# Nested chunk branches, three score parts and a ring of 23 tiles at the end of a graph-and-experts kernel

**Profile.** How to read it: one execution, slowest core, us unless ns; L and a number is a source line. 1 busy time by engine, 2 the same in 40 slices (tenths; PEclk the granted TensorE clock), 3 DMA queues, 4 the chain that set the end, 5 groups by cost and what they waited for, 6 DMA issues and landing times.

```text
span 2362.6 us, 32367 instructions
## 1 busy us (share of the span) xinstructions
PE 1849.7 (78%) x8909; PEld 1549.3 (66%) x8909; DVE 1024.0 (43%) x3567; ACT 1024.4 (43%) x3265; POOL 1655.4 (70%) x1684
## 2 busy tenths in 40 slices
PE   1578888888888777777999999999999898950044
PEld 0577788878878767766857777777776666740044
DVE  8556655555555655564700322322231312122275
ACT  4655666667576565402362333333332323220043
POOL 2777777777777777773777777777777777777430
PEclk7555555565555555555579999999999999985577
DMA  8933333333333333334412212212221211221657
GB/s 252 242 96 100 100 104 103 101 102 103 101 100 103 100 100 99 99 116 133 116 45 46 58 34 59 59 37 56 59 59 34 56 38 39 54 44 23 237 198 281
DMA packets 144917, 229.50 MB, mean 97 GB/s; under 512 B 42314, under 2 KB 101465, under 8 KB 144644
## 3 DMA queue, kind: packets, MB, share of 16 engines
q0 software_dynamic: 65856, 112.98, 20.1%
q1 hardware_dynamic: 78916, 114.93, 14.1%
HBM read 166.83 MB, written 60.96 MB: 96 GB/s over the span
## 4 chain that ended last, share of the span: by engine, by line
POOL 55%; issue 18%; PE 16%; DVE 4%; DMA 3%; ACT 2%; SPq 0%; DVEq 0%; POOLq 0%; ACTq 0%
POOL regC L643 28%; POOL grow L669 27%; PE bank L1590 4%; PE bank L1637 3%; PE bank L1647 2%; DMA regC<-x_d,regE 1%; PE bank L1621 1%; PE bank L1613 1%; PE bank L1686 1%; PE bank L1604 1%; ACT regA L698 1%; POOL grow L683 1%; DMA regB<-x_d 1%; PE bank L1648 1%; PE bank L1533 0%
## 5 line engine op out<-in xcount | busy, mean ns | idle before, releaser
L643 POOL DMA_INDIRECT regC<-x_d,regE x782 | 791.4, 1012 | 285.4 <-issue 232.1
L669 POOL DMA_INDIRECT grow<-node_d,srt x784 | 751.2, 958 | 238.9 <-issue 238.6
L1590 PE MATMUL bank<-regC 128*128 128x64 f32 x3128 | 672.1, 398 | 232.1 <-DMA regC<-x_d,regE 214.7
L1590 PEld LDWEIGHTS bank<-regC 128*128 128x128 f32 x3128 | 641.5, 308 | 256.3 <-DMA regC<-x_d,regE 229.1
L715 ACT ACTIVATE ol<-iof,sint 128x128 bf16<-128x128 f32 x1024 | 400.2, 391 | 61.3 <-PE bank L1501 60.1
L1157 DVE TENSOR_TENSOR regB<-regB,bank 128x128 f32 x782 | 223.2, 285 | 448.6 <-PE bank L1590 442.3
L1637 PE MATMUL bank<-regB,regC 128*128 (+2 forms) x1600 | 385.6, 393 | 32.6 <-ACT ol L829 32.0
L1647 PE MATMUL bank<-regC,ol 128*128 128x256 f32 x1568 | 386.6, 390 | 0.5 <-ACT ol L829 0.5
L829 ACT ACTIVATE ol<-bank,b1s 128x256 f32<-128x256 f32 (+1 forms) x400 | 176.5, 475 | 471.2 <-PE bank L1648 462.9
L1637 PEld LDWEIGHTS bank<-regB,regC 128*128 128x128 f32 x1600 | 298.7, 196 | 111.6 <-ACT ol L829 41.1
L1647 PEld LDWEIGHTS bank<-regC,ol 128*128 128x128 f32 x1568 | 293.7, 193 | 71.3 <-issue 31.9
(11 more groups left out here) (305 smaller groups left out, 1579.3 us busy)
## 6 DMA issues: line engine op xcount, KB each, us to landing
y_d<-regA SPq DMA_DIRECT2D x49, 512.0 KB, 3.5
regB<-y_d SPq DMA_DIRECT2D x27, 512.0 KB, 6.2
x_d<-regA SPq DMA_DIRECT2D x14, 896.0 KB, 4.2
grow<-node_d,srt POOLq DMA_INDIRECT x784, 2.4
regC<-x_d,regE POOLq DMA_INDIRECT x782
sums_d<-regA SPq DMA_DIRECT2D x32, 384.0 KB, 3.9
regA<-in_x_dram SPq DMA_DIRECT2D x12, 896.0 KB, 11.2
regC<-y_d SPq DMA_DIRECT2D x21, 512.0 KB, 6.4
```

The source lines that it names most:

```text
L643: pool.indirect_dma_start(rows[:, k % RS, :], None, x1_d, bass.IndirectOffsetOnAxis(ap=step_src[:, k:k + 1], axis=0)).then_inc(s_row[g % R ...
L669: pool.indirect_dma_start(gslot(h)[:, t, :], None, node_d, bass.IndirectOffsetOnAxis(ap=srcu[:, h * HT + t:h * HT + t + 1], axis=0)).then_ ...
L1590: ins = pe.matmul(slot(k)[:, m * WN:(m + 1) * WN], rows[:, k % RS, m * P:(m + 1) * P], onehot[:, k % OS, :], start=True, stop=True)
```

**Old kernel.**

| what | value |
|---|---|
| median of three runs | 2366.32 us |
| the profiled execution's own time | 2364.42 us |
| its span | 2362.6 us |
| TensorE, VectorE, ScalarE, GpSimd busy | 78%, 43%, 43%, 70% of the span |
| GpSimd's last gather of node rows starts | 2180.14 us |
| VectorE's last work of the last real chunk starts | 2192.06 us |
| first gather of sums for the scores | 2212.10 us |
| first and second gates ready (ScalarE's first diagonal) | 2264.93 and 2316.14 us |
| pace of a tile on TensorE, steady | 2.16 us |
| load of the last tile (`x2_d` part), issued at 2341.06 us, issue to use | 14.8 us |
| moved by the transfer engines from 2210 us to the end | 39.09 MB, mean 256 GB/s |

**Reference program.**

```python
# x [6250,256]; 1st layer: 100000 weighted edges, 2nd layer: 131072 edges; 4 experts, 4 heads
support = layernorm(x) @ octonion(weight)
x = x + tanh(batchnorm(segment_sum(edge_weight[:,None]*support[src], dst)))
z = layernorm(x)
h = (z @ W_gat).reshape(N, 4, 4); src, dst = edges + self loops
e = leaky_relu(a_src[src] + a_dst[dst]); ee = exp(e - segment_max(e, dst)[dst])
agg = segment_sum(h[src] * ee / (segment_sum(ee, dst) + 1e-16)[dst], dst) + b_gat
scores = (layernorm(agg)*ln_gamma + ln_beta).reshape(N, 4, 4).mean(1)     # per expert
w = softmax(top2(scores))
out = x + sum_e gate_e(w) * (gelu(z @ W1[e] + b1[e]) @ W2[e] + b2[e])
```

**Patch.** Four things. The branches of the chunks are nested, with one else-body that makes good all the turns left. GpSimd's gather of `frow` waits for the stores of real chunks only, by two counts that VectorE works out (`lcw`); a fill of `sums_d` with zeros is added early, and each store of sums waits for the one before it in its buffer. The scores are made in three parts (14, 17, 18 tiles); of the tiles, 32 are summed by TensorE and 17 by VectorE, and ScalarE serves the next part's score between its diagonals. The ring has 23 tiles, seven of them in `regA`; the first 16 are loaded before the store of turn 23.

```diff
-        fin = [regA[:, i * NT * HE:(i + 1) * NT * HE] for i in range(6)]
-        f4 = [regA[:, 6 * NT * HE + i * NT * H:6 * NT * HE + (i + 1) * NT * H] for i in range(16)]
+        fin = [regA[:, i * NT * HE:(i + 1) * NT * HE] for i in range(2)]
+        f4 = [regA[:, 2 * NT * HE + i * NT * H:2 * NT * HE + (i + 1) * NT * H] for i in range(5)]
+        YA = 2 * NT * HE + 5 * NT * H
         YB = NT * D // ((NE + 1) * D)
-        YR = YB + RC // ((NE + 1) * D)
-        PARTS = ((0, NT // 4 * 2), (NT // 4 * 2, NT))
+        YC = YB + RC // ((NE + 1) * D)
+        YR = YC + (NT * D - YA) // ((NE + 1) * D)
+        PARTS = ((0, 14), (14, 31), (31, NT))
+        BY_DVE = ((12, 13), (29, 30), (*range(31, 43), NT - 1))
+        BY_PE = tuple(tuple(n for n in range(n0, n1) if n not in own) for (n0, n1), own in zip(PARTS, BY_DVE))
...
+            sp.dma_start(sums_d[0:E2, :].rearrange("(p t) w -> p (t w)", p=P).rearrange("p (q z) -> p q z", z=P),
+                         every(zero[:, 0:P], RUN * W // P)).then_inc(s_adz, 16)
...
-            def store_sums(t, hf):
+            def store_sums(t, hf, before=None):
                 sp.wait_ge(s_lc, t + 1)
+                sp.sem_inc(s_begun, 1)
+                sp.wait_ge(s_lcd[hf], 16 * (t // 2 + 1) if before is None else before)
+                sp.sem_inc(s_begun, 1)
                 sp.dma_start(sums_d[0:E2, :].rearrange("(p t) w -> p t w", p=P)[:, bass.ds(t * CH, CH), :],
                              lc[:, hf, :, :]).then_inc(s_lcd[hf], 16)
...
-            for t in range(FT - LAG, TURNS):
+            for t in range(FT - LAG, FT - 1):
                 store_sums(t, t % 2)
             sp.wait_ge(s_yd[0], 16 * (FT + 2))
             sp.wait_ge(s_yd[1], 16 * (FT + 1))
+            for n in range(YC):
+                load_tile(n)
+            for t in range(FT - 1, TURNS):
+                store_sums(t, t % 2)
+            for a in s_lcd:
+                sp.wait_ge(a, 16 * (TURNS // 2 + 1))
             sp.wait_ge(s_fixed, 16)
...
-            LEAD = 4
+            LEAD = 2
...
-            for s in s_lcd:
-                pool.wait_ge(s, 16 * (TURNS // 2 + 1))
+            pool.wait_ge(s_lcw, 1)
+            made = [pool.value_load(lcw[0:1, a:a + 1], min_val=16, max_val=16 * (TURNS // 2 + 1)) for a in range(2)]
+            for a in range(2):
+                pool.wait_ge(s_lcd[a], made[a])
+                pool.sem_inc(s_begun, 1)
             pool.indirect_dma_start(frow[:, :], None, sums_d, bass.IndirectOffsetOnAxis(ap=fidx[:, :], axis=0)).then_inc(s_frow, 16)
...
+            def weights(q):
+                n0, n1 = PARTS[q]
                 hs = slice(n0 * H, n1 * H)
                 act.wait_ge(s_ma, 2 * q + 1)
                 act.activation(f4[2][:, hs], f4[2][:, hs], ACT.Exp)
                 act.activation(f4[3][:, hs], f4[3][:, hs], ACT.Exp).then_inc(s_mx, 1)
+                yield
                 act.wait_ge(s_sqv, q + 1)
                 act.activation(t49[:, 0, n0:n1], t49[:, 0, n0:n1], ACT.Sqrt, bias=eps[:, :], scale=1.0).then_inc(s_sqa, 1)
+                yield
                 act.wait_ge(s_ma, 2 * q + 2)
                 act.activation(f4[2][:, hs], f4[2][:, hs], ACT.Exp).then_inc(s_mx, 1)
+                yield
+            for _ in weights(0):
+                pass
+            for q in range(len(PARTS)):
                 act.wait_ge(s_gate, q + 1)
+                coming = weights(q + 1) if q + 1 < len(PARTS) else iter(())
+                for i, n in enumerate(BY_PE[q]):
+                    if i in (3, 6, 9):
+                        next(coming, None)
                     diagonals(n)
+                    if PE_ALL.index(n):
+                        sum_copy(PE_ALL[PE_ALL.index(n) - 1])
...
-            def chunk_or_none(t):
+            def chunks(t):
                 before_n = v.n
                 with dve.If(gathered > t * CH):
                     chunk(t)
+                    if t + 1 < TURNS:
+                        chunks(t + 1)
                 with dve.Else():
-                    dve.sem_inc(s_v, v.n - before_n)
-                    dve.sem_inc(s_sc, 1)
-                    dve.sem_inc(s_lc, 1)
-            for t in range(TURNS):
-                chunk_or_none(t)
+                    for _ in range(t, TURNS):
+                        dve.sem_inc(s_v, (v.n - before_n) // (TURNS - t))
+                    dve.sem_inc(s_sc, TURNS - t)
+                    dve.sem_inc(s_lc, TURNS - t)
+            chunks(0)
...
-            def combine(n0, n1):
-                for a in range(n0, n1, 4):
-                    pair = range(a, min(a + 4, n1), 2)
+            def combine(own):
+                for a in range(0, len(own), 2):
+                    pair = own[a:a + 2]
...
-                combine(n0, n1)
+                combine(BY_DVE[q])
```

More of the change, by code:

```diff
@@ L316, in gnn_moe @@
         lastk = sb("lastk", [P, 1])
+        lcw = sb("lcw", [P, 2], i32)
         sidx = sb("sidx", [P, NT], u32)
@@ L364, in grown, with summed @@
             return s_grow[r], (h // GR + 1) * (16 * HT)
-        fin = [regA[:, i * NT * HE:(i + 1) * NT * HE] for i in range(6)]
-        f4 = [regA[:, 6 * NT * HE + i * NT * H:6 * NT * HE + (i + 1) * NT * H] for i in range(16)]
-        assert 6 * NT * HE + 16 * NT * H <= NT * D
+        fin = [regA[:, i * NT * HE:(i + 1) * NT * HE] for i in range(2)]
+        f4 = [regA[:, 2 * NT * HE + i * NT * H:2 * NT * HE + (i + 1) * NT * H] for i in range(5)]
+        YA = 2 * NT * HE + 5 * NT * H
         YB = NT * D // ((NE + 1) * D)
-        YR = YB + RC // ((NE + 1) * D)
-        PARTS = ((0, NT // 4 * 2), (NT // 4 * 2, NT))
+        YC = YB + RC // ((NE + 1) * D)
[3 more added lines that the diff above has]
+        BY_PE = tuple(tuple(n for n in range(n0, n1) if n not in own) for (n0, n1), own in zip(PARTS, BY_DVE))
+        DVE_ALL = [n for own in BY_DVE for n in own]
+        PE_ALL = [n for own in BY_PE for n in own]
+        def summed(n):
+            return (s_cmb, DVE_ALL.index(n) + 1) if n in DVE_ALL else (s_cmbp, PE_ALL.index(n) + 1)
         def gate(n):
@@ L381, in ring @@
         def ring(b):
-            reg, k = (regB, b) if b < YB else (regC, b - YB)
-            return reg[:, k * (NE + 1) * D:(k + 1) * (NE + 1) * D].rearrange("p (e d) -> p e d", e=NE + 1)
+            reg, at = (regB, b) if b < YB else (regC, b - YB) if b < YC else (regA[:, YA:], b - YC)
+            return reg[:, at * (NE + 1) * D:(at + 1) * (NE + 1) * D].rearrange("p (e d) -> p e d", e=NE + 1)
         bank = [ctx.enter_context(nc.psum_tensor(f"bank{i}", [P, 512], f32)) for i in range(8)]
@@ L446, in gnn_moe @@
                              "s_fst", "s_fixed")]
-        s_esum = [sem("s_esum0"), sem("s_esum1")]
+        s_esum = [sem(f"s_esum{q}") for q in range(3)]
+        s_lcw = sem("s_lcw")
         s_dis, s_uns, s_gnn, s_ham = [sem(n) for n in ("s_dis", "s_uns", "s_gnn", "s_ham")]
@@ L569, in _ @@
             AHEAD = 4
+            sp.wait_ge(s_adz, 16 * 3)
             for t in range(LAG, AHEAD):
@@ L575, in _, with load_tile @@
                     store_y(i * 2 + hf)
-                    store_sums(i * 2 + (hf - LAG), (hf - LAG) % 2)
+                    store_sums(i * 2 + (hf - LAG), (hf - LAG) % 2, i * 16)
             sp.wait_ge(s_yo, (2 * FT + 1) * NE + 2)
             sp.dma_start(y_d[FT * TB:FT * TB + P, :, :], yo[:, 0, :, :]).then_inc(s_yd[0], 16)
-            for t in range(FT - LAG, TURNS):
+            def load_tile(n):
+                b, m = n % YR, (P if n < NT - 1 else LAST)
+                sp.dma_start(ring(b)[0:m, 0:NE, :], y_d[n * P:n * P + m, :, :]).then_inc(s_yl[b], 16)
+                sp.dma_start(ring(b)[0:m, NE, :], x2_d[n * P:n * P + m, :]).then_inc(s_yl[b], 16)
+            for t in range(FT - LAG, FT - 1):
                 store_sums(t, t % 2)
@@ L585, in store_out @@
                 m = P if k < NT - 1 else LAST
-                sp.wait_ge(s_cmbp if k % 2 else s_cmb, k // 2 + 1)
+                sp.wait_ge(*summed(k))
                 sp.dma_start(out[k * P:k * P + m, :], ring(k % YR)[0:m, NE, :]).then_inc(s_out[k % OB], 16)
-            LEAD = 4
+            LEAD = 2
             stored = 0
-            for n in range(NT):
-                b, m = n % YR, (P if n < NT - 1 else LAST)
+            for n in range(YC, NT):
                 if n >= YR:
@@ L597, in _ @@
                     sp.wait_ge(s_out[(n - YR) % OB], 16 * ((n - YR) // OB + 1))
-                sp.dma_start(ring(b)[0:m, 0:NE, :], y_d[n * P:n * P + m, :, :]).then_inc(s_yl[b], 16)
-                sp.dma_start(ring(b)[0:m, NE, :], x2_d[n * P:n * P + m, :]).then_inc(s_yl[b], 16)
+                load_tile(n)
             for k in range(stored, NT):
@@ L648, in _ @@
             pool.iota(icol, pattern=[[1, RUN]], base=0, channel_multiplier=0).then_inc(s_icol, 1)
-            pool.wait_ge(s_adz, 16 * 2)
+            pool.wait_ge(s_adz, 16 * 3)
             pool.wait_ge(s_seidx, 1)
@@ L877, in diagonals @@
             def diagonals(n):
-                j = n // 2
```

(52 more changed lines are left out.)

**Outcome.** The kernel now needs 0.5% less time.

The changed kernel takes 2355.13 us (median of five runs, 2353.31 to 2358.97) against 2366.32 us before (2365.35 to 2370.8); the ratio is 0.995 with a 95% interval of 0.9933 to 0.9966. It is 11.2 us faster; 26 us were forecast, and the time lies above the forecast range of 2330 to 2352 us.

What follows compares the result with a forecast made beforehand. GpSimd's row gathers bound most of the span, then one chain from last chunk to last output; empty turns, earlier gate and earlier last load cut the span from 2362.6 to 2336 us. Predicted time 2340 us, range 2330 to 2352.

Steps and rivals of the forecast that it cites:

- the first gate: Weights of the first score part, cut from 24 to 14 tiles: ready at about 2247 us instead of 2265.
- the issue of the last load: Start of the last tile's load once tile 25 is out: about 2315 us, landing near 2330.
- the last load holds the end: The last tile's load took 15 us and held the end at 2355.91 us; started earlier, it lands near 2330.
- the empty turns: After the last chunk, VectorE's 7.41 us on seven empty turns and GpSimd's wait for their stores: 2.5 us gained.
- what follows the last load: After the last tile's load lands: 2 us of sums and 4.6 us of output, span ending at 2336 us.
- The sums: Tile sums after the gate: TensorE's 32, with some 12 us of stalls, end at 2329 us; VectorE's 17 at 2331.
- The other side: Slower case: the zero fill holds up the row gathers for its whole 50 us, about 2385 us; slower given 0.03.
- Loading the first 16 tiles early: Early ring loads, falling where transfer engines are mostly free: 1 us allowed for them together with the zeros.

**Why the prediction was wrong.**

**Main cause of the measured outcome.** The kernel became 11.2 us faster because the first score part has 14 tiles and not 24: the first gate (the weights of the first part, without which no tile can be summed) was ready at 2250.5 us instead of 2264.9. With two parts of 24 and 25 tiles instead of three and nothing else changed, it took 2376.85 us against 2355.13. It did not become 26 us faster because after the gate the end took 102.8 us (before 97.7, forecast 89). There the ring of buffers set the pace, with at most one store issued beyond the one whose landing SyncE waited for (the diff's line `LEAD = 2`, in the kernel before 4), and then the last tile's load of 106 rows. With LEAD 4 the kernel took 2350.33 us, with 128 rows in that load 2347.83, with both 2345.19.

**The miss, term by term.** The forecast span was 2336 us, the measured one 2353.3. The first gate came 3.5 us later than forecast. From there to the issue of the last load it took 79.5 us (forecast 68), from its issue to its first sum 13.4 (forecast 15), and from there to the end 9.9 (forecast 6.6).

**Right: that the last load holds the end, and the first gate.** Ten gathers fewer and a narrower score were to bring the gate from 2265 to 2247 us; it came at 2250.5. The wait for the gathered sums fell by 13.5 us (13 forecast), the score from 20.6 to 16.5 us (17.6 forecast). The rest is the 4.45 us by which the last chunk ended later than in the one profile of before, and their cause stays open. In all seven profiles of kernels with the change that point lies later than the 2192.06 us of before, at 2193.11 to 2198.06 us. A part of it varies from one such kernel to the next: GpSimd's first gather of the second layer starts between 1190.4 and 1194.0 us (before 1191.3). A part doesn't: from that gather to the last one of its kind it took 990.6 to 992.3 us in all seven, and 988.8 before.

**Half right: the empty turns.** I expected 2.5 us from the one branch out of the chunks and from GpSimd's shorter wait. 1.4 us came (20.04 us from the last chunk to the first gather of sums, then 18.68), and hardly any of it from the nesting: VectorE's gap behind the last chunk was 7.41 us before, 7.25 with the flat branches put back into the changed kernel, and 6.57 to 7.29 in the six profiles with nested ones. GpSimd's gather of `frow` did start early, 4.7 us after the last chunk and not 12.6, so that VectorE no longer waited 0.94 us for it. But then VectorE's own chain, behind the gap, became the last: `arow` was written 15.4 us after the chunk, and the write of it to `sums_d` had waited 10.6 us. The Trainium skill, "Runtime: NRT & Kernel Launch", section "Instruction fetch mechanics", says that a taken branch to a target outside the two pages held must fetch its page first. The gaps may be of that kind, and in both kernels transfers of the instruction queue fall into them (three and two packets in 8 us), but no run here separates fetch from execution.

**Wrong: the issue of the last load.** The sum had it at 2315 us, "when tile 25 is out", 68 us after the gate; it was 79.5 us after it. Tile 25 was summed at 2313.5 us, 63 us after the gate, but its store was issued only at 2325.21, since SyncE takes tiles in order and needed 2.82 us for each. The last load reuses this tile's buffer and waits for the store's landing. I had read the diff's line `LEAD = 2` and given it no term. The numbers for it were there: in the trace of the kernel before an output store took 5.6 to 6.1 us to land (4.3 to 4.5 after the change), so that two stores under way cannot pass more than two tiles in one landing plus the issue of the loads. With LEAD 4 the load was issued 74.0 us after the gate, with LEAD 4 and the whole last load 74.5.

The 6 us that are left have two sources. With LEAD 4 the last load waits for tile 28 and not for tile 25. And tile 28's sum itself came 73.6 us after the gate, where it had come after 69.5 with LEAD 2. The larger lead makes every load wait for the sum of a later tile, and VectorE sums two reloaded tiles (29 and 30) before it starts the third score. ScalarE, in order, waited 3.46 us for that score. With LEAD 2 the same two tiles held VectorE up for 6.8 us, a wait that the forecast didn't have either. So neither value of LEAD is free: 2 binds at the end, 4 delays the third score.

**Wrong in size: what follows the last load.** I took the load as 15 us, which held (13.4 us from its issue to the first sum), and 6.6 us for sums and output; that was 9.9 us. 22 stores were still to be issued behind that load, where the kernel before had 13. This follows from the order of SyncE's loop with 23 buffers and LEAD 2, and not from the ring's being late. SyncE issued the last one at 2348.2 us, 2.7 us after its tile was summed. The load also has a cost beside its own length, since it holds up the issue of the stores behind it: the first five took SyncE 8.31 us, and 2.65 us when the load had 128 rows. The Trainium skill, "DMA: Bandwidth & Descriptors", section "Why a DMA increments its semaphore by 16 and not by 1", has a rule for this: a transfer is spread over the largest number of engines up to 16 that divides the outermost dimension of both its sides. For 106 rows that would be two engines, for 128 sixteen. The trace agrees. Between 2334 and 2336 us, when the load of 106 rows ran almost alone, the busy share of the 16 engines was 0.13 and they moved 53 GB/s; with 128 rows it was 0.79 and 252 GB/s during the load, which took 5.7 us in place of 13.1.

**The sums.** TensorE was forecast to end 82 us after the gate; its last copy was done 85.8 us after it. 32 tiles at 2.16 us are 69 us of that. VectorE, but for the last tile, was done after 77.5 us. The forecast had it at 2331 us, 84 us after its gate, and that number does not follow from its own terms: three scores of 55 us in all from 2229 us on and 17 tiles at 1.85 us come to 2316. Nothing hung on it, as the last load was taken to be the last. With both links mended (LEAD 4 and 128 rows) the end came 90.5 us after the gate, against the 89 of the sum. This is luck in part: the load was issued 6.5 us later than in the sum and was used after 7.5 us instead of 15, and the execution profiled was the shortest of four, 3.0 us under their median.

**The other side.** The zero fill was to hold up the row gathers for 50 us. The first 178 of them, during which it runs, were busy 185.7 us against 185.9 before, and the first layer's last gather started at 1088.6 to 1088.9 us in three of the profiles with the fill, at 1091.5 to 1092.2 in four, and at 1089.5 before. The 2385 us named for this case are not the forecast's 2340 plus 50 either. Loading the first 16 tiles early is worth no measurable time (2357.38 us without it, 2355.13 with it).

**What to carry to other kernels.**

In a ring of buffers whose stores and loads one engine issues in order, the number of stores allowed under way is a term of the sum. In this kernel two stores under way let a tile pass every 2.82 us, though a sum took TensorE 2.16 us. Look in the chain for store, landing, load, store, landing, load, and compare the moment a tile is ready with the moment its store goes out. A larger number is not free, since it makes the early loads wait for later sums; here a third value, or one that grows towards the end, was not tried. Count also the stores that are left behind the last load. Moving the start of the final phase forward is worth its full amount only until the next pace takes over. And try a short last tile at the full 128 rows where the source has them: here it moved more bytes and took 7.3 us less.

**What was not expected of the hardware.**

- A load of 106 rows of 4 KB and 1 KB took 13.1 us from issue to use in the changed kernel, one of 128 rows 5.7 us at the same place in the same queue. The five stores issued after it took 8.31 and 2.65 us to issue, one of them alone 5.03 us behind the 106 rows.
- Leaving seven chunks by one branch and 25 nested exits took VectorE 6.57 to 7.29 us in six profiles, skipping them one by one 7.25 and 7.41 us in two: one branch in place of seven made next to no difference.
- 12.6 MB of zeros in pieces of 512 bytes, written beside gathers of 1 KB rows, raised the traffic of the first 200 us from 186 to 249 GB/s and changed the busy time of the first 178 gathers by 0.2 us.
